# Two-layer graph attention and expert kernel: half-by-half stages put in another order on every engine

### Which function is being tuned?

```python
def L0_gnn(h_target, h_neigh, adj, E):      # 8 heads of 16
    msg = h_neigh[None] + E[adj]            # only adjacent pairs (adj = 1) count
    q, k, v = h_target @ Wq.T + bq, msg @ Wk.T + bk, msg @ Wv.T + bv
    s = einsum('bhd,bnhd->bhn', q, k) / sqrt(16)
    s = where(adj == 0, -1e9, s)
    return einsum('bhn,bnhd->bhd', softmax(s) * (adj > 0), v) @ Wo.T + bo

def L0_ffn(x):
    Hd = gelu(x @ W1 + b1)                               # 512 x 512
    probs = softmax(Hd @ Wg + bg); best = argmax(probs)
    return sum_e where(best == e, probs[e] * (Hd @ Wd[e] + bd[e]), 0)

def L1_gnn(f, adj):
    Qn, Kn = cos_normalize(f @ Wq.T), cos_normalize(f @ Wk.T)
    att = softmax(where(adj > 0, Kn @ Qn.T, -9e15))
    return 0.5 * (att @ f, or f where a row has no neighbour) + 0.5 * f

def L1_ffn(x):                                           # top 2 of 8 gate logits
    return sum_e w[e] * (gelu(x @ W1[e] + b1[e]) @ W2[e] + b2[e])

x = x + L0_gnn(layernorm(x), h_neigh, adj, E)
x = x + L0_ffn(layernorm(x))
x = x + L1_gnn(layernorm(x), adj)
x = x + L1_ffn(layernorm(x))
```

### What does the change do?

- Constant rows of keys: those of heads 2 and 3 are now made by ScalarE from the identity; the others are issued behind the keys and queries of pairs 1 and 2 on the SyncE queue. Low keys of a head come right behind its high ones.
- PE in step 0 makes second scores ahead of the new first scores, and first scores lead by 2 units beyond a step (before by 3), from step 3 on by 3 and then 4. Units 4 to 9, where there were 4 to 10, stand ahead of the second maxima's transpose. The values of half 1 are made earlier.
- The negated maximum is a tensor_reduce with an added constant column in place of a tensor_scalar.
- GpSimd: the addition to the values in four pieces, each low part in two; more chunks are split ahead of the roots f0 and f1.
- The routing of a half is cut into first_logits and first_gates. Hidden rows of half 1 are made within tile 1; logits and routing of half 1 within tile 2 and 3; the outputs of half 1's attention go around the hidden rows of half 0. ScalarE and VectorE follow that order.

```diff
...
-            staged_ones = big[b, H:2 * H - 2, :]
-            sp.dma_start(staged_ones, ones.rearrange("p (h n) -> p h n", h=H - 2)).then_inc(S["ld_ones"], 16)
+            staged_ones = big[b, H:2 * H - 4, :]
+            sp.dma_start(staged_ones, ones.rearrange("p (h n) -> p h n", h=H - 4)).then_inc(S["ld_ones"], 16)
             sp.dma_start(rows_sb[:, :], rows.partition_broadcast(P)).then_inc(S["ld_rows"], 16)
             for c in range(FRONT_CHUNKS):
                 load_chunk(sp, c)
             sp.wait_ge(S["zeroed_k"], 1)
-            stack_keys_hi(sp, 2)
-            stack_keys_hi(sp, 3)
-            sp.wait_ge(S["ld_ones"], 16)
-            stack(sp, k_st[b, 2:H, :], staged_ones, S["ones_made"])
-            stack_keys_lo(sp, 2)
-            stack_keys_lo(sp, 3)
+            for h in (2, 3):
+                stack_keys_hi(sp, h)
+                stack_keys_lo(sp, h)
             stack_queries_hi(sp, 2)
             stack_queries_lo(sp, 2)
+            sp.wait_ge(S["ld_ones"], 16)
+            stack(sp, k_st[b, 4:H, :], staged_ones, S["ones_made"])
             stack_queries_hi(sp, 3)
             stack_queries_lo(sp, 3)
...
-                nc.gpsimd.tensor_tensor(lo, raw, hi, ALU.subtract).then_inc(S["split"], 1)
+                nc.gpsimd.tensor_tensor(lo[:, half_cols(0)], raw[:, half_cols(0)], hi[:, half_cols(0)], ALU.subtract)
+                nc.gpsimd.tensor_tensor(lo[:, half_cols(1)], raw[:, half_cols(1)], hi[:, half_cols(1)], ALU.subtract)\
+                    .then_inc(S["split"], 1)
...
-            nc.gpsimd.tensor_tensor(v_sb[:, :, :], v_sb[:, :, :],
-                                    r_("bv").unsqueeze(1).to_broadcast([P, T, 2 * P]), ALU.add)\
-                .then_inc(S["v_biased"], 1)
+            for n in range(T):
+                nc.gpsimd.tensor_tensor(v_sb[:, n, :], v_sb[:, n, :], r_("bv"), ALU.add).then_inc(S["v_biased"], 1)
...
-            for c in range(WD_CHUNKS, 15):
+            for c in range(WD_CHUNKS, 16):
                 split(c)
             power("ln2b")
             pool.wait_ge(S["lone_made"], 1)
             for t in range(T):
                 last = nc.gpsimd.tensor_tensor(diag[:, t, :], ident, lone[:, t:t + 1].to_broadcast([P, P]), ALU.mult)
             last.then_inc(S["diag_made"], 1)
-            split(15)
-            split(16)
+            for c in range(16, 21):
+                split(c)
             power("f0")
-            split(17)
-            split(18)
+            for c in range(21, N_CHUNKS):
+                split(c)
             power("f1")
             norms(0)
-            for c in range(19, N_CHUNKS):
-                split(c)
+            norms(1)
             power("f2")
-            norms(1)
             norms(2)
             power("f3")
             norms(3)
...
+            stack_queries_lo(act, 1)
             values_copy(0)
-            stack_queries_lo(act, 1)
             mask_copy(0)
             max_into_queries(0)
+            values_copy(1)
             exponentials(0)
+            b = slice(3 * BLOCK, 4 * BLOCK)
+            nc.scalar.copy(k_st[b, 2:4, :], ident[b, 3 * BLOCK + 2:3 * BLOCK + 4].unsqueeze(2)
+                           .to_broadcast([BLOCK, 2, N])).then_inc(S["ones_first"], 1)
             exponentials(1)
             max_into_queries(1)
-            values_copy(1)
             exponentials(2)
+            mask_copy(1)
             max_into_queries(2)
             exponentials(3)
-            mask_copy(1)
             for k in range(2, STEPS):
...
-                if k == 7:
-                    rows_high(0)
                 exponentials(2 * k + 1)
+            rows_high(0)
...
-            logits_copy(0)
             high_part(13)
             high_part(14)
+            logits_copy(0)
             attended_copy(1)
-            logits_function(0)
             for c in range(15, 19):
                 high_part(c)
+            logits_function(0)
             rows_high(1)
+            for c in range(19, 22):
+                high_part(c)
             for c in range(KT):
                 hidden_first(1, c)
-            for c in range(19, N_CHUNKS):
-                high_part(c)
+            high_part(22)
+            high_part(23)
+            logits_copy(1)
             def features_copy(t):
...
             features_copy(0)
             lengths(0)
-            logits_copy(1)
+            logits_function(1)
             features_copy(1)
             keys_normed(0)
+            lengths(1)
             keys_copy(0)
-            logits_function(1)
-            lengths(1)
             keys_normed(1)
+            features_copy(2)
             keys_copy(1)
-            features_copy(2)
             lengths(2)
             keys_normed(2)
             keys_copy(2)
...
-                nc.vector.tensor_scalar(negm[:, tiles_of(hf), c:c + 2], mx[:, tiles_of(hf), 2 * p:2 * p + 2], LEAST_MAX,
-                                        -1.0, ALU.max, ALU.mult).then_inc(S["negm_made"], 1)
+                nc.vector.tensor_reduce(negm[:, tiles_of(hf), c:c + 2], mx[:, tiles_of(hf), 2 * p:2 * p + 2, :], AX,
+                                        ALU.max, negate=True).then_inc(S["negm_made"], 1)
...
-                if n == 27:
+                if n == 29:
                     normalise(0, 0)
-                if n == 28:
                     normalise(0, 1)
...
-            first_routing(0)
             first_rows(1)
+            first_logits(0)
+            first_rows_normed(1)
+            top_numbers(range(0, 2))
+            first_rows_low(1)
+            first_gates(0)
             combine(0, 0)
-            first_rows_normed(1)
             combine(0, 1)
-            first_rows_low(1)
+            for c in range(KT):
+                hidden_low(1, c)
             rows_centred(0)
-            hidden_low(1, 0)
             combine(1, 0)
             rows_normed(0)
-            hidden_low(1, 1)
-            hidden_low(1, 2)
-            hidden_low(1, 3)
             combine(1, 1)
             rows_centred(1)
+            first_logits(1)
+            top_numbers(range(2, 4))
+            first_gates(1)
             bound(0)
-            first_routing(1)
             combine(2, 0)
             rows_normed(1)
             combine(2, 1)
+            bound(1)
             rows_centred(2)
-            bound(1)
             combine(3, 0)
             rows_normed(2)
+            combine(3, 1)
             bound(2)
-            combine(3, 1)
             rows_centred(3)
             scaled(x2, f_sb, [T - 1], f"f{T - 1}", S["fr"])
             bound(T - 1)
...
             score_a(3)
             mask_back(0)
+            values(1)
             negmax_rows(0)
-            score_a(4)
-            score_a(5)
             for i in range(4):
                 score_b(0, i)
-                score_a(6 + i)
-                if i == 2:
-                    values(1)
+                score_a(4 + i)
+            score_a(8)
+            score_a(9)
+            mask_back(1)
             negmax_rows(1)
-            score_a(10)
-            woven = {(1, 3): [(mask_back, (1,))],
-                     (2, 3): [(weighted_values, (0, 0, 0))], (3, 0): [(weighted_values, (0, 0, 1))],
-                     (3, 1): [(weighted_values, (0, 0, 2))], (3, 2): [(weighted_values, (0, 0, 3))],
+            woven = {(2, 3): [(weighted_values, (0, 0, 0)), (score_a, (18,))], (3, 0): [(weighted_values, (0, 0, 1))],
+                     (3, 1): [(weighted_values, (0, 0, 2)), (score_a, (21,))], (3, 2): [(weighted_values, (0, 0, 3))],
                      (4, 2): [(weighted_values, (0, 1, 0)), (weighted_values, (0, 1, 1))],
                      (4, 3): [(weighted_values, (0, 1, 2)), (weighted_values, (0, 1, 3))],
                      (5, 1): [(outputs_back, (0,))], (6, 0): [(attended_back, (0,))],
-                     (6, 2): [(project_out, (0,))], (7, 2): [(rows_back, (0,))]}
+                     (6, 2): [(project_out, (0,))], (7, 3): [(rows_back, (0,))]}
+            lead = 2
             for k in range(1, STEPS):
                 for i in range(4):
                     if i == 3 and k + 1 < STEPS:
                         negmax_rows(k + 1)
-                    n = 4 * (k + 1) + i + A_LEAD
+                    n = 4 * (k + 1) + i + lead
                     if n < UNITS:
                         score_a(n)
                     score_b(k, i)
                     for step, args in woven.get((k, i), ()):
                         step(*args)
+                        if step is score_a:
+                            lead += 1
...
+            for n in range(T):
+                weighted_values(1, 0, n)
             first_hidden(0)
-            for gg in range(2):
-                for n in range(T):
-                    weighted_values(1, gg, n)
-            experts_by_part(0, 0, [(1, outputs_back, 1), (1, logits, 0), (2, attended_back, 1), (2, logits_back, 0),
-                                   (3, project_out, 1)])
-            experts_tile(1, [(6, rows_back, 1)])
```

(46 more changed lines are left out.)

### What did one profiled run look like?

The page is one execution under the profiler, slowest core; times in us unless marked ns, Lnnn a source line. Parts: engine busy times, 40 slices in busy tenths (PEclk is TensorE's granted clock), DMA queues, the critical chain, the costliest instruction groups (busy, mean ns, idle before and its releaser), DMA issues.

```text
span 178.5 us, 2593 instructions
## 1 busy us (share of the span) xinstructions
PE 154.7 (87%) x848; PEld 111.7 (63%) x848; DVE 119.2 (67%) x330; ACT 94.2 (53%) x183; POOL 83.0 (47%) x94
## 2 busy tenths in 40 slices
PE   7993596999988999985998078998999999999993
PEld 2351364746666677864875053784878878888782
DVE  4785379857585156888418925137399699998872
ACT  2364054746758853519235023661589588766900
POOL 8889408999954995295177202203000003333320
PEclk9998599999999999999999858999999999999999
DMA  5999458991000765000000000000000000000001
GB/s 188 313 244 192 121 161 283 278 297 57 4 2 0 244 195 213 0 0 2 4 0 0 0 0 0 0 4 0 0 0 0 0 6 2 0 0 0 4 0 59
DMA packets 6941, 12.81 MB, mean 72 GB/s; under 512 B 1096, under 2 KB 2128, under 8 KB 6864
## 3 DMA queue, kind: packets, MB, share of 16 engines
q1 hardware_dynamic: 5952, 11.89, 22.4%
q0 software_dynamic: 288, 0.30, 1.0%
q10 hardware_dynamic: 688, 0.46, 0.9%
HBM read 10.28 MB, written 0.26 MB: 59 GB/s over the span
## 4 chain that ended last, share of the span: by engine, by line
PE 64%; DVE 17%; DMA 5%; ACT 4%; issue 4%; POOL 3%; SPq 1%; POOLq 1%; DVEq 0%
PE ps L1145 59%; DVE x L972 3%; DMA k_st<-h_lo 3%; DVE ps L837 2%; POOL root L412 2%; DMA x_sb<-in_x 2%; DVE xn L807 1%; DVE stats L789 1%; DVE negm L847 1%; ACT part L577 1%; SPq L309 1%; POOL o_sb L437 1%; POOL rs L429 1%; ACT big L741 1%; DVE mv L797 1%
## 5 line engine op out<-in xcount | busy, mean ns | idle before, releaser
L837 DVE CUSTOM_DVE_ANT_0 ps<-ps,mask 128x512 f32<-128x512 f32 x32 | 22.0, 702 | 10.7 <-PE ps L1145 10.7
L437 POOL TENSOR_TENSOR o_sb<-o_sb,part 128x512 f32<-128x512 f32 x6 | 8.3, 1386 | 41.0 <-DVE part L1104 41.0
L741 ACT ACTIVATE big<-ps,early_sb 128x512 f32<-128x512 f32 x32 | 20.7, 682 | 8.2 <-PE ps L1145 8.2
L556 ACT ACTIVATE big<-ps 128x1024 f32<-128x1024 f32 x16 | 16.4, 1024 | 14.8 <-PE ps L1145 14.5
L1145 PE MATMUL ps<-k_st,q_st 96*128 96x512 f32 x32 | 15.2, 487 | 6.0 <-DMA k_st<-h_lo 3.9
L1145 PE MATMUL ps<-q_st,k_st 128*128 128x256 f32 x64 | 19.3, 387 | 0.0
L412 POOL TENSOR_TENSOR root<-base,minus_half 128x2 f32<-128x2 f32 (+2 forms) x9 | 6.2, 689 | 25.2 <-DVE base L800 25.2
L424 POOL TENSOR_TENSOR w_lo<-w_raw,w_hi 128x512 fp32r<-128x512 f32 x12 | 15.5, 1291 | 1.0
L1145 PE MATMUL ps<-maskT,identb 128*128 128x512 bf16 (+2 forms) x39 | 15.0, 385 | 0.4 <-ACT big L681 0.4
L1145 PEld LDWEIGHTS ps<-q_st,k_st 128*128 128x128 f32 x64 | 13.1, 204 | 1.1
L1067 DVE TENSOR_TENSOR w_hi<-big,w_hi 128x512 fp32r<-128x512 f32 x16 | 13.4, 871 | 0.5 <-ACT w_hi L749 0.3
(11 more groups left out here) (244 smaller groups left out, 397.3 us busy)
## 6 DMA issues: line engine op xcount, KB each, us to landing
w_raw<-in_chunks SPq DMA_DIRECT2D x12, 256.0 KB, 8.1
adj_sb<-in_adj SPq DMA_DIRECT2D x4, 256.0 KB, 4.8
k_raw<-in_chunks SPq DMA_DIRECT2D x4, 256.0 KB, 3.2
big<-in_chunks SPq DMA_DIRECT2D x4, 256.0 KB, 3.9
late_sb<-in_late SPq DMA_DIRECT2D x1, 980.0 KB, 7.6
sel<-late_sb SPq DMA_DIRECT2D x1, 512.0 KB, 10.9
q_raw<-in_chunks SPq DMA_DIRECT2D x2, 256.0 KB, 4.4
early_sb<-in_early SPq DMA_DIRECT2D x1, 387.0 KB, 3.4
```

Of the source, the lines that this page charges most:

```text
L437: nc.gpsimd.tensor_tensor(acc[:, :], acc[:, :], part[:, e % 2, :], ALU.add).then_inc(S["acc_made"], 1)
L556: nc.scalar.activation(big[:, 2 * h:2 * h + 2, :], ps[:, b:b + 2, :], ACT.Exp, scale=DH ** -0.5)\
L741: nc.scalar.activation(whole[:, c, :], ps[:, (c + 1) % 4, :], ACT.Gelu, bias=e_("fb1", i, E * KT)).then_inc(S["h_act"], 1)
L837: nc.vector.tensor_tensor_reduce(out=ps[:, n % 2, :], in0=ps[:, n % 2, :], in1=mask[:, t, :], scale=1.0, scalar=-3e38, op0=ALU.add, op1=AL ...
```

### How long did it take before?

| | |
|---|---|
| time, median of 3 | 181.66 us (180.74 to 181.79) |
| profiled execution | 180.33 us, span 178.5 us |
| busy: PE, DVE, ACT, POOL | 154.7, 119.2, 94.2, 83.0 us |
| PE busy in 40 slices | 7993596999988999985998078998999999999993 |
| DVE busy in 40 slices | 4785379857585156888418925137399699998872 |
| granted PE clock in 40 slices | 9998599999999999999999858999999999999999 |
| chain that ended last | PE 64%, DVE 17%, DMA 5%, ACT 4%, issue 4%, POOL 3% |
| combining of experts (L972, DVE) | 32 operations, mean 349 ns |
| long addition to the values (L461, POOL) | 2.36 us, from 27.56 us on |

### What happened to the run time?

The edit saved 9.1% of the run time.

The changed kernel takes 164.99 us (median of 4 runs, 164.44 to 165.26) against 181.72 us for the kernel before in the same comparison: a ratio of 0.9086, with an interval of 0.9046 to 0.9126. It is 16.7 us faster.

The account below looks back on a forecast made before the run. The prediction took TensorE (PE) to bound most stretches, busy for 154.7 of 178.5 us, with gains only in its stops. Terms of 2.5 + 1 + 2 + 6 = 11.5 us led from 181.66 to 170.0 us, range 165.5 to 176.5.

Parts of the forecast that it names:

- the front's term: First attention's scores: earlier low keys and second scores save 2.5 us of PE's waits, the maxima operation 1 us.
- a clock loss for the stop of 6.1 us in tile 3: Tile 3: PE ran at a granted 0.60 behind the normed-keys wait; recovering this is included in the 6 us gain.
- The middle: Half 1's hidden products, moved inside tile 1, remove PE's 1.9 us wait for the Gelu: 2 us.
- The main term: Tiles 2 and 3: earlier routing of half 1 fills VectorE's idle 7 us; normed-keys wait mostly goes: 6 us of 6.3.
- The forecast wait of VectorE for ScalarE's function: Routing of half 1: ScalarE's function stands behind tile 0's key lengths, made in tile 3; VectorE waits some 3 us.
- The way to the other side: Longer POOL queue, ScalarE's weight copies and moved PE steps add larger waits: about 184.5 us; slower by over 1%: 0.05.

Follow-up runs that it names:

- the function first: Changed kernel with ScalarE's function for half 1's gates ahead of tile 0's key lengths, its table loaded while ScalarE waits: 164.53 us, ratio 0.9106 to the kernel before.
- the function first and the hidden products one part sooner: Changed kernel with ScalarE's half 1 gate function ahead of tile 0's key lengths, half 1's hidden products behind part 4 of tile 1, not 5: 164.13 us.

### Why the prediction had the direction right and the size wrong

**The main cause of the outcome.** Most of the 16.7 us were won in the first attention's scores, where PE stands still less and is no longer granted a lower clock behind its stops. PE opens the experts' tile 0, the first work behind the scores, 8.8 us sooner (63.57 us before, 54.79 after), of which 6.2 us are stops and 2.6 the clock. Two things make up these 8.8 us. The first are the front (the SyncE queue with the low keys ahead of the constant rows, two heads' constant rows made by ScalarE, the low queries of pair 1 ahead of the values' copy, second scores ahead) and the maxima part (the negated maxima as tensor_reduce, and GpSimd's addition to the values in four pieces). Put together into the kernel before, they open tile 0 6.7 us sooner and make it 6.6 us faster (174.97 against 181.53 us). The second are VectorE's two normalisations of half 0 behind a later maximum: with them put back, the changed kernel opens tile 0 2.2 us later and takes 166.81 us against 164.99.

**The step that failed: the front's term.** The prediction counted the stop for the keys, 3.9 us, gave the new order 2.5 us of it, and gave the maxima operation 1 us: 3.5 us in all, where 6.6 were measured. It priced each wait by its own length and added. Three things were missing:

- The clock behind a stop. From 14 to 20 and 20 to 26 us the kernel before was granted 0.69 and 0.74, between the two levels of 1.2 and 2.4 GHz, after PE had stood still for 3.9 us. With nothing but 16 idle products put in that stop, the clock was 1.00 and the kernel 1.9 us faster by the ratio (0.9 to 2.9); the traces show 1.1 us of it up to the third maxima operation. The prediction counted a clock loss for the stop of 6.1 us in tile 3, and none here.
- The parts need each other. In the kernel before, the front alone gave 3.1 us by the ratio and the maxima operation alone 0.8 (without the addition's pieces), but the front with the whole maxima part gave 6.0 by the ratio, 6.6 by the medians. Taking the maxima part out of the changed kernel cost 4.4 us: the held operation, 2.10 us long, stops PE for 1.24 us, and the clock is 0.75 from 20 to 26 us and 0.79 from 26 to 35. Idle products in that stop bring the clock back to 1.00 there and 1.9 of the 4.4 us with it. A front that runs ahead and meets the next stop loses its lead and its clock there. What the four pieces do by themselves stays open.
- The stop itself varies. The 3.9 us come from an execution that was 1.3 us faster than its kernel's median. With only the maxima operation changed, and nothing of the copies, an execution stood still for 6.5 us at the same place and was granted 0.50 from 20 to 26 us. How long the stop is in an average execution, no trace here says.

What drove the front was named only in part. The constant rows went through the queue ahead of the low keys: with that queue order restored, the changed kernel takes 170.2 us. But the low queries of pair 1 were nearly as late. With the key queue alone mended, the kernel before gains 1.5 us and waits 2.0 us for those queries instead. The prediction did not mention that ScalarE now issues them ahead of its copy of the values. PE's own order, which it did name, is worth 1 to 2 us.

**A term left out.** The normalisations of half 0, some 1.3 us of VectorE, moved from behind maxima 27 and 28 to behind 29. There PE waited for single maxima, 0.8 us in two waits from 50 to 52 us, and after the change it does not wait between 33 us and tile 0. The diff showed the move, and the prediction gave it nothing; it was worth 1.8 us by the medians, 2.2 us at tile 0.

**The middle came out, by two waits and not by one.** Forecast were 2 us for the hidden products of half 1 made inside tile 1, all of it the wait for the Gelu. Tile 2 opens 11.0 us sooner against 8.8 for tile 0, so 2.2. But the wait for the Gelu went from 1.95 to 0.57 us, which is 1.4; the other 0.8 us is a wait of PE for VectorE's low rows, which the forecast did not count and which is gone too. That the sum fits is in part luck. With the hidden products behind tile 1 again, the one execution that kept its clock lost 1.3 us and the ratio 2.8, with a clock of 0.72 behind the wait.

**The main term was about right, and no longer the main one.** Forecast 6 us, measured 4.9. The longest stop, 6.1 us for normed keys, is 1.8. The last combination starts at 90.35 us in place of 108.14, 17.8 us sooner, but 1.7 us of that are given back because the keys of tile 2 still go through their round, for which PE waits 1.8 us. The forecast wait of VectorE for ScalarE's function came as told, 2.3 us against "some 3", and it reaches PE: in tile 3 PE stands still for 1.5 us at 84 us, which it did not before and does not with the function first. What this wait costs at the end shows only with the clock cared for: the function first and the hidden products one part sooner gave 164.1 us at a clock of 0.79 behind tile 3, and 162.6 us once idle products kept it at 1.00. How much of that each of the two gives was not measured.

**The way to the other side did not occur.** The longer POOL queue and ScalarE's copies put no new wait above 0.6 us in PE's way before tile 3.

**The sum** of what was measured at the milestones is 8.8 + 2.2 + 4.9 = 15.9 us of span (16.7 us by the medians); the forecast was 3.5 + 2 + 6 = 11.5. The prediction also said that nothing shortens PE's work; its busy time fell by 4.6 us, by the clock. The range was too narrow on the fast side: it allowed the clock for one stop only.

The hold agrees with what the Trainium skill says in "SBUF — State Buffer", section "Who interferes with whom": VectorE and GpSimd share a port pair, whoever starts first keeps it for the whole instruction, tensor_scalar can need it and tensor_reduce on trn2 never does. Here tensor_scalar on 4 columns, which took 0.17 us elsewhere, took 2.04 us in the kernel before, beside GpSimd's addition of 2.36 us, and both ended at 29.9 us; in the run that restored both it took 2.10 us. tensor_reduce took 0.16 us beside the same addition.

### What carries over to other kernels?

Price a stop of the matmul engine by its length and by the granted clock of the stretch behind it, and check every stop, not just the largest: filling one with idle products takes one line and tells the clock's share. Compare the mean granted clock of the executions too: here the executions of one variant that kept it were up to 3 us faster than the others. A stop that a copy causes should be read from more than one trace, since it was 3.9 us in one and 6.5 in another. When several stops follow each other, a fix of one shows little until the next is fixed too, so judge a bundle by putting it in and by taking each part out. Small copies that something waits for go ahead of large constant ones on every queue, also on the one that a compute engine issues from.

### What did the runs show of the hardware?

- A stop of only 1.24 us of PE, behind a stretch that was busy for 5.3 of 6 us, was followed by granted clocks of 0.75 and 0.79 over the next 15 us of windows; a stop of 3.9 us by 0.69 and 0.74 over 12 us, one of 6.5 us by 0.50 from 20 to 26 us. In other executions stops of about 1.8 us behind tile 3 left it at 1.00 (the changed kernel) or at 0.79 (three variants). Which of the two a stop brings was not predictable from its length here.
- It was not even the same for one kernel: in the variant with function first and hidden products sooner, one execution kept a mean granted clock of 1.00 and took 162.81 us, three had 0.99 and took 164.0 to 164.7.
- 32 KB copies from one queue took 2.9 us from issue to landing, and 4.8 us with 256 KB of constant rows issued among them. With 384 KB, in the kernel before, they took 5.1 us, and in two variants with the same queues 5.9 and 7.8: a single trace gives no firm figure.
- A tensor_scalar on 4 columns took 0.17 us when free and 2.04 to 2.16 us beside a GpSimd addition of 128 rows by 1024; a tensor_reduce with the same result took 0.16 us beside it.
- With the clock held up in the scores by idle products, it fell to 0.79 from 92 to 100 us in the profiled execution of that variant. Two variants without these products show the same, and two other executions of this one kept a mean clock of 1.00, so the idle products are not shown to be the cause.
